# Neural memory and four-bit network: two written stages made into one straight-line stage

### Which function is being tuned?

```python
k, v, q = (_causal_dwconv(hidden @ W.T, cw, cb) for the three)
alpha = (jax.nn.sigmoid(hidden @ aW.T + ab) * 0.1).mean(-1)
eta = (jax.nn.sigmoid(hidden @ eW.T + eb) * 0.9 + 0.05).mean(-1)
theta = (jax.nn.softplus(hidden @ tW.T + tb) * LR).mean(-1)
...
for c0 in range(0, S, CHUNK):                      # 8 chunks of 64 tokens
    g = _grad_fn(W_state, k[:, sl], v[:, sl]) * GRAD_SCALE   # of sum((silu(k W1') W2' - v)^2)
    gn = jnp.maximum(jnp.linalg.norm(g, axis=-1, keepdims=True), EPS)
    g = g * jnp.minimum(MAX_GRAD_NORM / gn, 1.0)
    # scan over the tokens: Sm = et * Sm - tt * gt;  Wm = (1 - at) * Wm + Sm
    h = jax.nn.silu(jnp.einsum('btd,btod->bto', q[:, sl], W1t))
    outs.append(jnp.einsum('bto,btpo->btp', h, W2t))
out = retrieved @ Wo.T
out = out * jax.lax.rsqrt(jnp.mean(out * out, -1, keepdims=True) + EPS) * norm_g
return out * (hidden @ gW.T + gb)

def fp4_quant_dequant(x):                          # blocks of 16 along the last dim
    scale = jnp.maximum(jnp.max(jnp.abs(xb), axis=-1, keepdims=True) / 6.0, 1e-12)
    xn = xb / scale
    idx = jnp.searchsorted(_MID, jnp.abs(xn))      # 0.25, 0.75, 1.25, 1.75, 2.5, 3.5, 5.0
    q = _GRID[idx] * jnp.sign(xn) * scale          # 0, 0.5, 1, 1.5, 2, 3, 4, 6
...
h = jax.nn.silu(fp4_linear(x, w_gate)) * fp4_linear(x, w_up)
return fp4_linear(h, w_down)
```

### What was edited?

Both layers become one function, `memory_and_fp4`, with nothing in loops. The weights are quantised inside the preparation of the memory, whose constants come packed in 14 transfers beside three for the weights. Both groups share one operation wherever possible (128 partitions of 2x64 tokens). In the chunk stage sequence k of the network runs between the steps of chunk k of the memory on every engine. All seven thresholds are counted on VectorE; Pool keeps the sign times scale and a power. The state is kept compact (128x192 instead of block-diagonal 128x384), updated by forty 32x32 matrix products per chunk, and spread into the block-diagonal form by copies on VectorE and ScalarE. In the lists of a chunk, `hidden`, `error`, `slope`, `norms`, `clip`, `read_hidden` and `read_weights` are the memory's steps of before, for both groups at once; `front` and `finish` are the network's. The output stage turns x again on TensorE instead of keeping it, and folds norm_g into the gate weights.

```diff
...
-def count_low(u):
-    lo, ab = part("lo", u), part("ab", u)
-    v.wait_ge(S["ab_ready"], number[u] + 1)
-    step(nc.vector.tensor_scalar(lo, ab, 0.25, None, ALU.is_gt))
-    for mid in (0.75, 1.25, 1.75):
-        step(nc.vector.scalar_tensor_tensor(out=lo, in0=ab, scalar=mid, in1=lo, op0=ALU.is_gt, op1=ALU.add))
...
-    v.wait_ge(S["hi_ready"], i + 1)
-    step(nc.vector.scalar_tensor_tensor(out=lo, in0=lo, scalar=0.5, in1=part("hi", u), op0=ALU.mult, op1=ALU.add))
-    step(nc.vector.scalar_tensor_tensor(out=lo, in0=part("ab", u), scalar=2.5, in1=lo, op0=ALU.is_gt, op1=ALU.add))
...
-    nc.gpsimd.tensor_scalar(hi, ab, 5.0, 2.0, ALU.is_gt, ALU.mult)
-    step(nc.gpsimd.tensor_scalar(one, ab, 3.5, None, ALU.is_gt))
-    nc.gpsimd.tensor_tensor(hi, hi, one, ALU.add).then_inc(S["hi_ready"], 1)
-    g.wait_ge(S["sg_ready"], i + 1)
-    nc.gpsimd.tensor_tensor(part("ms", u), part("sg", u), bcast(part("am", u), 2, QB), ALU.mult).then_inc(S["ms_ready"], 1)
...
-            m = nc.vector.tensor_tensor(upd[:, g].rearrange("p (a s) x -> p a s x", a=2), psW[:, :, 0:3 * P].rearrange("p a (s x) -> p a s x", s=3), bcast(bcast(bd[:], 1, 3), 1, 2), ALU.mult)
...
+def memory_and_fp4(nc, X, XF, c, wm, wf):
...
+    for k, n in enumerate(("w_gate", "w_up")):
+        sp.dma_start(raw[0:ROWS4, k].rearrange("p (a b) c -> p a (b c)", a=4), wf[n].rearrange("(a p) c -> p a c", p=ROWS4)).then_inc(S["raw_loaded"], 16)
+    sp.dma_start(raw[:, 2, 0:22].rearrange("p b c -> p (b c)"), wf["w_down"]).then_inc(S["raw_loaded"], 16)
+    L = S["loaded"]
+    for a, n in ((wp, "c_wp"), (cw, "c_cw"), (cb, "c_cb"), (mean, "c_mean"), (pick, "c_pick"), (pick1, "c_pick1"), (start, "c_start"), (inj, "c_inj"), (woT, "c_woT"), (gwT, "gWT")):
+        sp.dma_start(a[:], wm[n]).then_inc(L, 16)
+    sp.dma_start(gb[:], wm["gb"].unsqueeze(0)).then_inc(L, 16)
+    sp.dma_start(ng[:], rows(wm["norm_g"])).then_inc(L, 16)
+    for g in range(G):
+        sp.dma_start(Wc[:, g], wm["c_W"]).then_inc(L, 16)
+    sp.wait_ge(L, 14 * 16)
+    sp.wait_ge(S["raw_loaded"], 48)
...
+    for n in range(4):
+        turn_x(n)
+    project(0)
+    for n in range(4, 8):
+        turn_x(n)
+    project(1)
+    means(0)
+    means(1)
+    picks(0)
+    products()
+    for r in (1, 2, 3):
+        picks(r)
+    turn_k()
+    thetas()
...
+    def weights(k):
+        if k == 0:
+            v.wait_ge(S["raw_loaded"], 48)
+        fp4(nc, v, wstep, wsrc(k), wdst(k), t, lambda: v.sem_inc(S["w_xn"], 1), lambda: v.wait_ge(S["w_sign"], k + 1))
+        v.sem_inc(S["w_quantised"], 1)
...
+    def token_decay(r):
+        b0 = 4 + 2 * (r % 2)
+        v.wait_ge(S["picked"], r + 1)
+        nc.vector.tensor_scalar(m64[:, 0], ps[:, b0, :], -0.1, 1.0, ALU.mult, ALU.add)
+        nc.vector.tensor_scalar(m64[:, 1], ps[:, b0 + 1, :], 0.9, 0.05, ALU.mult, ALU.add).then_inc(S["m64_read"], 1)
+        v.wait_ge(S["m64_read"], r + 1)
+        step(nc.vector.tensor_tensor(m64[:], m64[:], bcast(start[:, 0, :], 1, 2), ALU.mult))
+        step(nc.vector.tensor_tensor_scan(s64[:], m64[:, 1], inj[:], 0.0, ALU.mult, ALU.add))
+        nc.vector.tensor_copy(mse[:, :, r], s64[:].rearrange("p (c t) -> p c t", c=NC)[:, :, CH - 1])
+        step(nc.vector.tensor_tensor_scan(mw[:, r, :], m64[:, 0], s64[:], 0.0, ALU.mult, ALU.add))
...
+    weights(0)
+    conv(0)
+    weights(1)
+    conv(1)
+    decay(0)
+    decay(1)
+    token_decay(0)
+    softplus(0)
+    softplus(1)
+    token_decay(1)
+    weights(2)
+    token_decay(2)
+    token_decay(3)
+    v.wait_ge(S["kq_ready"], 1)
...
+    def update(k):
+        pe.wait_ge(R["hw"], k + 1)
+        pe.wait_ge(R["tok"], k + 1)
+        pe.wait_ge(R["squared"], k + 1)
+        for g in range(G):
+            s = grp[g]
             for r in range(4):
+                q = quad[r]
+                o = psA[q, g, 0:192].rearrange("p (i a c) -> p i a c", i=3, a=2)
+                for a, kx in enumerate((kw, ks)):
+                    nc.tensor.matmul(o[:, 0, a, :], kx[s, k, q], src[s, k % 2, 1, q], start=True, stop=True, tile_position=(64 * g, 32 * r))
+                    nc.tensor.matmul(o[:, 1, a, :], hw[s, a, q], src[s, k % 2, 0, q], start=True, stop=True, tile_position=(64 * g, 32 * r))
+                m = nc.tensor.matmul(o[:, 2], src[s, k % 2, 0, q], hw[s, :, q], start=True, stop=True, tile_position=(64 * g, 32 * r))
+        m.then_inc(R["upd"], 1)
...
+    inner_state(0)
+    turn_x(0)
+    gate_matrix(0, 0)
+    for k in range(NC):
+        if k > 0:
+            read_inner(k - 1)
+        predict(k)
+        up_matrix(k, 0)
+        if k > 0:
+            turn_h(k - 1, 1)
+        back(k)
+        gate_matrix(k, 1)
+        by_token(k)
+        up_matrix(k, 1)
+        if k > 0:
+            down(k - 1, 1)
+            read_products(k - 1)
+        if k + 1 < NC:
+            turn_x(k + 1)
+        if k > 0:
+            read_outer(k - 1)
+        update(k)
+        turn_h(k, 0)
+        if k + 1 < NC:
+            gate_matrix(k + 1, 0)
+            inner_state(k + 1)
+        down(k, 0)
+    read_inner(NC - 1)
+    turn_h(NC - 1, 1)
+    read_products(NC - 1)
+    down(NC - 1, 1)
+    read_outer(NC - 1)

...
+    def count(u):
+        hi, lo, ab = part("one", u), part("lo", u), part("ab", u)
+        v.wait_ge(F["ab_ready"], number[u] + 1)
+        nc.vector.tensor_scalar(hi, ab, 5.0, 2.0, ALU.is_gt, ALU.mult)
+        step(nc.vector.tensor_scalar(lo, ab, 0.25, None, ALU.is_gt))
+        for low, high in ((0.75, 3.5), (1.25, 2.5)):
+            nc.vector.scalar_tensor_tensor(out=hi, in0=ab, scalar=high, in1=hi, op0=ALU.is_gt, op1=ALU.add)
+            step(nc.vector.scalar_tensor_tensor(out=lo, in0=ab, scalar=low, in1=lo, op0=ALU.is_gt, op1=ALU.add))
+        step(nc.vector.scalar_tensor_tensor(out=lo, in0=ab, scalar=1.75, in1=lo, op0=ALU.is_gt, op1=ALU.add))
...
+    def move(k):
+        at = k * CH + CH - 1
+        v.wait_ge(R["upd"], k + 1)
+        grad = psA[:, :, 0:192].rearrange("p g (i a c) -> p g i a c", i=3, a=2)
+        for g in range(G):
+            m = nc.vector.scalar_tensor_tensor(out=t3[:, g], in0=Sc[:, g], scalar=A[:, 1, g, at:at + 1], in1=grad[:, g, :, 0, :], op0=ALU.mult, op1=ALU.add)
+        chain(m)
+        if k > 0:
+            v.wait_ge(R["w_rest"], k)
+        for g in range(G):
+            m = nc.vector.scalar_tensor_tensor(out=Wc[:, g], in0=Wc[:, g], scalar=A[:, 0, g, at:at + 1], in1=t3[:, g], op0=ALU.mult, op1=ALU.add)
+        m.then_inc(R["wc"], 1)
+        v.wait_ge(R["wc"], k + 1)
+        for r in (0, 1):
+            m = nc.vector.tensor_copy(W3[quad[r], (k + 1) % 2, :, :, quad[r]], Wc[quad[r]])
+        m.then_inc(R["w_half"], 1)
+        if k > 0:
+            v.wait_ge(R["s_spread"], k)
+        for g in range(G):
+            m = nc.vector.scalar_tensor_tensor(out=Sc[:, g], in0=Sc[:, g], scalar=A0[:, g, k:k + 1], in1=grad[:, g, :, 1, :], op0=ALU.mult, op1=ALU.add)
+        m.then_inc(R["s_done"], 1)
...
+    X0, X1 = units[0], units[1]
+    front(X0)
+    front(X1)
+    count(X0)
+    finish(X0)
+    for k in range(NC):
+        h0, h1 = ("h", k, 0), ("h", k, 1)
+        x1 = ("x", k + 1, 0) if k + 1 < NC else None
+        hidden(k)
+        if x1:
+            count(x1)
+        error(k)
+        if not x1:
+            if k > 0:
+                read_hidden(k - 1)
+        front(h0)
+        slope(k)
+        if x1:
+            finish(x1)
+            if k > 0:
+                read_hidden(k - 1)
+        norms(k)
+        count(h0)
+        if k > 0:
+            read_weights(k - 1)
+        clip(k)
+        front(h1)
+        finish(h0)
+        move(k)
+        if k > 0:
+            add(k - 1)
+        count(h1)
+        if k + 2 < NC:
+            front(("x", k + 2, 0))
+        finish(h1)
+    read_hidden(NC - 1)
+    read_weights(NC - 1)
+    add(NC - 1)
...
+    def power(k):
+        g_.wait_ge(R["n2"], k + 1)
+        nc.gpsimd.tensor_tensor(nn[:, 0], nn[:, 0], half[:], ALU.pow).then_inc(R["pow"], 1)
+
+    def scale(u):
+        i = number[u]
+        if i >= 2:
+            g_.wait_ge(F["quantised"], i - 1)
+        g_.wait_ge(F["sg_ready"], i + 1)
+        nc.gpsimd.tensor_tensor(part("ms", u), part("sg", u), bcast(part("am", u), 2, QB), ALU.mult).then_inc(F["ms_ready"], 1)
...
+    def turn(n):
+        if n >= 2:
+            pe.wait_ge(R["xg"], n - 1)
+        for j in range(4):
+            m = nc.tensor.transpose(psX[:, n % 2, j * P:(j + 1) * P], XF[:, n, 1 + j, :], ident[:])
+        m.then_inc(R["turned"], 1)
+
+    def project(n):
+        g, q = n // 4, quad[n % 4]
+        if n >= 2:
+            pe.wait_ge(R["taken"], n - 1)
+        for j in range(4):
+            m = nc.tensor.matmul(psY[:, n % 2, j * P:(j + 1) * P], RET[q, g, j * P:(j + 1) * P], woT[q, :], start=True, stop=True)
+        m.then_inc(R["y"], 1)
+
+    def gate(n):
+        pe.wait_ge(R["xg"], n + 1)
+        for j in range(4):
+            o = psE[:, n % 2, j * P:(j + 1) * P]
```

(251 more changed lines are left out.)

898 lines of the change are left out of this document (355 added, 543 removed).

### What does the profiler show before the change?

The page is one execution under the profiler, slowest core; times in us unless marked ns, Lnnn a source line. Parts: engine busy times, 40 slices in busy tenths (PEclk is TensorE's granted clock), DMA queues, the critical chain, the costliest instruction groups (busy, mean ns, idle before and its releaser), DMA issues. The chain is left out here.

```text
span 6631.3 us, 159046 instructions
## 1 busy us (share of the span) xinstructions
PE 5114.5 (77%) x66175; PEld 3132.5 (47%) x66184; DVE 4426.9 (67%) x6690; ACT 2321.3 (35%) x3151; POOL 3243.7 (49%) x1930
## 2 busy tenths in 40 slices
PE   4999699889979997998899789967777585145634
PEld 2555355445544454554455445547755463014523
DVE  4455399779958995997799689941147452264488
ACT  1444355435534552554355345510023221011112
POOL 4720277557737772775477367713013477300056
PEclk8899899999989998999999999975578676555566
DMA  3000100000000000000000000014112124200000
GB/s 103 2 3 2 28 9 10 22 10 11 9 21 12 12 7 24 10 10 21 10 12 9 21 12 12 7 40 172 57 53 62 38 65 93 51 0 0 0 4 13
DMA packets 228088, 175.24 MB, mean 26 GB/s; under 512 B 130841, under 2 KB 199464, under 8 KB 225768
## 3 DMA queue, kind: packets, MB, share of 16 engines
q1 hardware_dynamic: 201288, 127.75, 6.7%
q0 software_dynamic: 25856, 34.30, 2.1%
q10 hardware_dynamic: 288, 3.34, 0.1%
HBM read 102.94 MB, written 50.96 MB: 23 GB/s over the span
## 5 line engine op out<-in xcount | busy, mean ns | idle before, releaser
L1180 POOL TENSOR_TENSOR Lrn<-Lss,Lmhalf 128x16 f32<-128x16 f32 x384 | 1119.3, 2915 | 531.2 <-DVE Lss L1096 531.2
L936 PE MATMUL LpsT<-Luw,LxsT 128*32 128x512 f32 x6144 | 822.2, 606 | 58.4 <-issue 34.5
L1186 POOL TENSOR_TENSOR Lra<-Lra,Lrn 128x1024 f32<-128x1024 f32 x384 | 730.5, 1902 | 45.4 <-POOL Lrn L1180 30.4
L1027 ACT ACTIVATE LU<-LpsT 128x512 f32<-128x512 f32 x768 | 456.9, 595 | 539.1 <-PE LpsT L936 539.0
L1092 DVE TENSOR_REDUCE Lss<-Lsq 128x16 f32<-128x1024 f32 x384 | 466.6, 1215 | 152.9 <-ACT Lsq L1023 150.6
L1198 POOL TENSOR_TENSOR Lpr<-Lpr,Lrden 128x1024 f32<-128x1024 f32 x192 | 365.2, 1902 | 285.2 <-DVE Lrden L1158 285.2
L1114 DVE TENSOR_TENSOR Lra<-Lra,Lrb 128x1024 f32<-128x1024 f32 x384 | 468.9, 1221 | 6.5
L924 PE MATMUL LpsK<-Lwqk,LxsT 128*128 128x512 f32 x768 | 396.8, 641 | 45.7 <-ACT LkT L1044 32.3
L957 PE MATMUL LpsU<-LkT,LqT 64*32 64x64 f32 x24576 | 425.6, 219 | 0.0
L924 PE MATMUL LpsQ<-Lwqk,LxsT 128*128 128x512 f32 x768 | 390.2, 631 | 36.9 <-ACT LqT L1032 15.6
L957 PEld LDWEIGHTS LpsU<-LkT,LqT 64*32 64x32 f32 x24576 | 384.1, 109 | 63.2 <-issue 46.6
(11 more groups left out here) (588 smaller groups left out, 10649.0 us busy)
## 6 DMA issues: line engine op xcount, KB each, us to landing
Rtoep<-Kernels SPq DMA_DIRECT2D x8, 4096.0 KB, 13.5
Lwqk<-L_ffn_Wqkv SPq DMA_DIRECT2D x7, 1024.0 KB, 5.0
Lxs<-XF SPq DMA_DIRECT2D x50, 128.0 KB
Lxs<-XF SPq DMA_DIRECT2D x50, 127.0 KB
LxsA<-LXA SPq DMA_DIRECT2D x48, 128.0 KB
LxsA<-LXA SPq DMA_DIRECT2D x48, 127.0 KB
BySlot<-L_ffn_c_empty SPq DMA_DIRECT2D x1, 5152.0 KB, 33.0
Cxb<-BySlot SPq DMA_DIRECT2D x16, 322.0 KB, 3.2
```

The lines of the kernel that those rows point to most:

```text
L936: m = nc.tensor.matmul(psT[32 * q:32 * q + 32, :], xsT[:, par, j, 32 * n:32 * n + 32], uw[:, q, :, :], start=True, stop=True, tile_positio ...
L1027: nc.scalar.activation(U[:, j, n, :], psT[:], ACT.Copy).then_inc(S["u_copied"], 1)
L1180: nc.gpsimd.tensor_tensor(rn[:, 16 * s:16 * s + 16], ss[:, 16 * s:16 * s + 16], mhalf[:, 16 * s:16 * s + 16], ALU.pow).then_inc(S["rn_read ...
L1186: nc.gpsimd.tensor_tensor(A, A, bcast(rn[:, 16 * s:16 * s + 16], 2, LD), ALU.mult).then_inc(S[nrm], 1)
```

### How long did it take before?

| | |
|---|---|
| median of 3 runs | 6629.44 us |
| profiled execution: time, span | 6633.18 us, 6631.3 us |
| busy over the span: TensorE, VectorE, ScalarE, Pool | 5114.5, 4426.9, 2321.3, 3243.7 us |
| last block: constants of the memory loaded | 5741.5 to 5781 us |
| memory prepared | 5781 to 5949 us |
| eight chunks | 5949 to 6231 us |
| output of the memory | 6231 to 6300 us |
| weights of the network quantised | 6300 to 6336 us |
| network, and the result stored | 6336 to 6631 us |

### What was expected?

The last block's stages do not overlap, and VectorE bounds the merged stage. 365 merged, 117 preparation, 71 output and 8 for stage ends make 561 us instead of 879, 318 less: 6310 us, range 6260 to 6365.

### Did it help?

The changed kernel takes 6253.49 us (median of 4 runs, 6250.51 to 6256.81) and the kernel before takes 6629.91 us beside it (4 runs, 6621.75 to 6632.57). The profiled execution after took 6251.55 us, with a span of 6249.7 us.

The account below looks back on a forecast made before the run.

Parts of the forecast that it names:

- VectorE bounds the merged stage: Chunks and network merged: one chunk's waits are filled with one sequence's work, leaving VectorE as the bound; 566 us become 365.
- The VectorE sum: Merged stage: 246 us for the network plus 67 for the memory, roughly halved from 133, make 313 us of VectorE.
- The allowance for stalls: Merged stage: stalls, including forty small products before each state update, plus fill and drain raise 313 us to 365.
- some 20 us of waits: Preparation: waits counted beside about 90 us of VectorE and loads of about 7 us, making 117 us.
- 8 us for the ends of stages: Last block: 8 us added for stage ends to the merged stage, preparation and output, giving 561 us.
- Blocking by Pool: Network thresholds: moving or changing three per unit costs about 31 us; less slowing beside busy Pool returns 30, so 246 stays.
- The preparation: Constants, preparation and weights: 243.5 us become 117, with about 90 us of VectorE behind loads and waits.
- The slower side: Merged stage: in-order queues block each other, a chunk with its sequence costs over 83 us; chance of slower 0.02.

### Why was the prediction right in direction and too cautious in size?

It said 6310 us, 6260 to 6365, and 6253.5 us was measured.

**The main cause of the gain.** The kernel became 376 us faster because the last block's VectorE work became less and, above all, because VectorE stands idle far less. Before, VectorE was busy for 545 us of the block's 889.5 (the sums over its stretches, closing store included); after, for 405 of 504.3. So of 385 us, 140 are work saved and 245 are idle time saved: 158 in the chunks and the network, 94 in the preparation with its loads and weights, and some 8 lost again in the output. Further, 4.5 us were lost ahead of the block, and the rest of the difference to 376 lies between profiled executions and medians. The largest part that one run could isolate is the merging of the order: with the memory's chunks and the network's sequences put back one after the other, and the operations left alone, this stretch took 425.4 us and not 325.8, 99.6 us more, and the kernel 6348.6 us. That worth of the order includes what TensorE's clock, lower without the merging, takes; the two were not separated.

**"VectorE bounds the merged stage": right.** It is busy for 296.1 of 325.8 us. With one threshold left out it had 19.9 us less and the stage was 20.3 us shorter; with the two groups done apart it had 32.9 us more and the stage was 35.1 us longer.

**The VectorE sum: near, and too high.** 246 us for the network plus 67 for the memory, 313 in all, were forecast for the stage. The run with the stages one after the other shows the parts: 246.7 and 57.2 us. The memory, halved in the forecast from 133 us, fell by more than half. In the merged stage VectorE was busy for 296.1 us, 17 less than forecast. For the preparation 90 us were forecast and 86.5 measured.

**The allowance for stalls: the step that failed.** To 313 us the prediction added 52 for stalls, fill and drain, and named the forty small products before each state update as a stall. The stage measured 29.7 us beside VectorE's work: 12.4 of listed waits inside the chunks, 6.4 at the two ends, and the rest in gaps that the list of waits does not show. The products are issued while VectorE works on network units; in the chunk that was read, their sum is ready 2.3 us before VectorE comes for it, and in no chunk does VectorE wait for it. Only with the stages one after the other do they show, as 33.9 us of waits in eight chunks. The thought was true of the chain by itself; merging is what hides it. The same caution stood in the preparation, where "some 20 us of waits" and 7 of loads became 13.3 us in all, and in 8 us for the ends of stages, which were not there. In all, 87 us of such allowances were forecast and 43 measured.

**The account of the miss.** The block was forecast at 561 us and measured 493.9 before its store: 39 us less in the merged stage, 17 in the preparation, 3 in the output and 8 at the ends. By kind, 44 of these 67 us are allowances for waits, 20 are VectorE work (17 of them in the merged stage) and 3 are the output. Of the 67 us, 4.5 were lost ahead of the block, where the change does nothing, and 5 lie between the profiled executions and the medians. That leaves, but for about 1 us of rounding, the 57 us between 6310 and 6253.5.

**Blocking by Pool: right in kind.** The prediction let the end of the blocking (30 us) pay for the thresholds that move to VectorE (31 us), so that the network keeps 246 us. It does where it runs by itself, with the stages one after the other: 246.7 us. In the merged stage the move pays clearly. With 5.0 and 3.5 put back on Pool, VectorE gave up operations that take 33 us in the kernel after (12.6 for 5.0; 40.4 for 3.5 and 2.5 together, and so half of it for 3.5) and yet was busy for 25.5 us more, so by this estimate some 58 us of blocking came in; the kernel took 6286.3 us.

**The preparation: right in its main parts.** 243.5 us became 99.8. VectorE's first wait for loads fell from 36.9 to 4.6 us: the 79 transfers were issued one after another over 36.7 us, the 17 over 7.7 us, and the weights come first among them. With the groups done apart the preparation took 18.9 us more. How the rest divides between the loads, the weights' stage taken inside and the other rewriting was not separated.

**The memory and the network without the merging.** With the stages one after the other the chunks took 159.6 us where they had taken 282, and the network 265.8 where it had taken 284. Of the chunks' gain, 75 us are VectorE work; the two groups done together account for some 33 of these, by the run with the groups apart in the merged stage, and the rest, between the compact state and the other rewriting, was not separated.

**The slower side did not come near.** It was a chunk with its sequence above 83 us because queues block each other; the measured spacing is 39.2 us. The prediction's time for a chunk of 88 us, 6660 us, does not quite go with that 83: eight times 5 us more than the 6629 us of before is 6669.

### What carries over to other kernels?

When a stage with a long chain of waits and a stage bound by one engine's list are independent, count the fuller engine's work in both and expect the merged stage to last little longer than that sum: here 10% more, with 12.4 us of listed waits in 325.8. Do not add the waits of the chain a second time as stalls; name for each the work of the other stage that lies in front of its consumer, and allow a stall only where there is none. Before giving work to an engine that looks idle, find out whether its operations hold up those of the engine that sets the time.

### What did the runs show of the hardware that was not expected?

**An operation held until the end of Pool's.** A VectorE operation that takes 0.43 us took 1.55 us where it started 0.11 us after one of Pool, and ended 0.28 us after it; one that reads a tile in PSUM, where TensorE leaves its products, started with Pool's and was not held. From the timelines of Pool and VectorE of the kernel after:

```profile
5906.02 1.38 POOL L3160 TENSOR_TENSOR Mc_ms<-Mc_sg,Mc_am 128x704 f32<-128x704 f32 x1 [10.21 <-DVE Mc_xq L3032]
...
5921.62 1.39 POOL L3160 TENSOR_TENSOR Mc_ms<-Mc_sg,Mc_am 128x704 f32<-128x704 f32 x1 [10.94 <-ACT Mc_sg L2888]
```

```profile
5906.13 1.55 DVE L3101 TENSOR_TENSOR Mc_h2w<-Mc_h,MA 128x256 f32<-128x256 f32 x1
...
5921.62 0.53 DVE L3078 SCALAR_TENSOR_TENSOR Mc_t<-MSc,MA,Mc_psA 128x96 f32<-128x96 f32 x2
5922.19 1.16 DVE L3083 SCALAR_TENSOR_TENSOR MWc<-MWc,MA,Mc_t 128x96 f32<-128x96 f32 x2
...
6163.29 0.43 DVE L3101 TENSOR_TENSOR Mc_h2w<-Mc_h,MA 128x256 f32<-128x256 f32 x1
```

And the same two operations with the memory's chunks before the network's sequences, in a stretch where Pool does nothing:

```profile
5988.72 0.55 DVE L3088 SCALAR_TENSOR_TENSOR MWc<-MWc,MA,Mc_t 128x96 f32<-128x96 f32 x2
...
5992.34 0.42 DVE L3106 TENSOR_TENSOR Mc_h2w<-Mc_h,MA 128x256 f32<-128x256 f32 x1
```

Both kinds stand in the second stretch of the kernel after: the pair that reads the products (Mc_psA) takes 0.53 us, and the pair behind it, whose tiles all lie in SBUF, takes 1.16 us and ends 0.34 us after Pool's operation; without Pool it takes 0.55 us. The Trainium skill, page "SBUF — State Buffer", section "Who interferes with whom", says that a VectorE instruction with two SBUF inputs contends with a GpSimd (Pool) instruction that reads SBUF, and that the pair of ports that the two engines share is an exclusive lock. These rows agree: 1.55 us beside Pool and 0.43 without, 1.16 and 0.55, and no hold on the pair with a PSUM operand.

**TensorE's clock in the two orders.** With the memory's chunks by themselves the granted clock was 0.50, the 1.2 GHz level, over all of their 159.6 us, in which TensorE was busy for 106.9. In the merged stage, with a like share (215.5 of 325.8 us), the mean was 0.68, so part of it ran at the 2.4 GHz level. What raised it was not tried. The forty products of one update took 2.6 us in the merged stage, at a granted clock of 0.70, and 3.3 us at 0.50 with the memory by itself. In the merged stage the clock hardly reaches the time, since VectorE waits for TensorE's results there for only 9.4 us in all.
